# The second half takes W1's chunks in the order 2, 3, 4, 1, and layer 2's parameters are requested and worked a chunk later

### Which function is being tuned?

```python
h = jnp.einsum('bdc,cid->bci', x, W1) + b1[None]
h = (h - m1[None]) * (g1[None] * jax.lax.rsqrt(v1 + EPS)[None]) + be1[None]
h = jax.nn.relu(h)
y = jnp.einsum('bci,cdi->bcd', h, W2) + b2[None]
y = (y - m2[None]) * (g2[None] * jax.lax.rsqrt(v2 + EPS)[None]) + be2[None]
w = jax.nn.sigmoid(jnp.transpose(y, (0, 2, 1)))
```

### Which lines change?

In the second half's squeeze phase step j works feature chunk (j + 1) mod 4, both of x and of W1. So its first three chunks are loaded back from DRAM, the first of them behind x's first tile of that half, and W1's chunk 0 is loaded raw during step 2 and prepared in step 2's second tile; four of its lots lie in `spread`, once that is stored. No lot of W1 is scaled or transposed around the change of halves (`LEAD` 8 becomes 0). The 20 requests for layer 2's parameters (32 KB each) move from between the first half's second x tile to behind chunk 1's first x tile; their arithmetic moves from chunk 0's second tile and chunk 1's first to chunk 1's first alone. The delayed store of `spread` moves from the second half's step 0, second tile, to step 1, first tile.

```diff
-    LEAD = (LOT, RAW * LOT)
+    LEAD = (LOT, 0)
+        def slice_of(half, phase, j):
+            return (j + 1) % CHUNKS if half > 0 and phase == 0 else j
         def is_loaded(half, phase, j):
-            return half > 0 and (phase, j) in KEPT
+            return half > 0 and (phase, slice_of(half, phase, j)) in KEPT
+        def kept_number(half, phase, j):
+            return KEPT.index((phase, slice_of(half, phase, j)))
...
-            if half == 0 and phase == 0 and j > 0 and q >= RAW:
+            if phase == 0 and j > 0 and q >= RAW:
                 return RAW + MORE + q - RAW
...
+                if half > 0 and home >= RAW + MORE:
+                    for p in range(PIECES):
+                        sp.wait_ge(last_stored[p], 16 * half)
...
                 load_x(0, 0, LAST_T, p)
-                for k in range(5):
-                    sp.dma_start(prm2[k][p * PAIRS:(p + 1) * PAIRS]...,
-                                 layer2[k][:, bass.ts(p, P)]...).then_inc(params_loaded[1], 16)
...
                     for p in range(PIECES):
                         load_x(half, j + 1, 0, p)
                         load_lots(half, 0, j + 1, RAW + p, RAW + p + 1)
-                    if half == 0 and j == 1:
-                        sp.wait_ge(bn2_worked, 1)
-                        sp.dma_start(kept_rows[:, :], prm2[0]).then_inc(rows_kept, 16)
+                    for k in range(CHUNKS if half + j == 0 else 0):
+                        for n in range(5):
+                            sp.dma_start(prm2[n][k * PAIRS:(k + 1) * PAIRS]...,
+                                         layer2[n][:, bass.ts(k, P)]...).then_inc(params_loaded[1], 16)
...
                             load_x(half + 1, 0, t, p)
+                        if t == 0 and is_loaded(half + 1, 0, 0):
+                            for p in range(PIECES):
+                                load_kept(0, 0, p)
...
                     def of_first_tile(g):
                         rest_of_first(g)
+                        if half == 0 and j == 1 and g == 8:
+                            root(2, prm2[5])
                         store_kept_early(half, j, g)
+                        if half > 0 and j == 1 and g % SPAN == 1:
+                            store(half - 1, LAST_J, LAST_T, g // SPAN)
...
-                        if first and half == 0 and g == 5:
-                            root(2, prm2[5])
-                        if first and half > 0 and g >= GROUPS - 2 * PIECES and g % 2 == 1:
-                            store(half - 1, LAST_J, LAST_T, (g - LAST_G) // 2 + PIECES - 1)
...
-                        if half == 0 and t == LAST_T and g % 2 == 1:
-                            layer2_step(g // 2)
...
-                            if half == 0 and t == 0 and g % 2 == 1:
-                                layer2_step(GROUPS // 2 * j + g // 2)
+                            if half == 0 and j == 1 and t == 0 and g > 5:
+                                layer2_step(g - 6)
```

More of the change, by code:

```diff
@@ L203, in piece, with kept_piece @@
             return slice(p * SPAN * BANK, (p + 1) * SPAN * BANK)
-        def kept_piece(phase, j, p):
-            n = KEPT.index((phase, j)) * C * P + p * SPAN * BANK
+        def kept_piece(number, p):
+            n = number * C * P + p * SPAN * BANK
             return kept_w[:, n:n + SPAN * BANK]
@@ L246, in load_x @@
                 sp.dma_start(x_tile(half, t)[:, p * n:(p + 1) * n, :],
-                             x[row:row + P, bass.ds(j * P + p * n, n), :]).then_inc(x_loaded[t], 16)
+                             x[row:row + P, bass.ds(slice_of(half, 0, j) * P + p * n, n), :]).then_inc(x_loaded[t], 16)
             def load_lot(half, phase, j, q):
@@ L259, in load_lot @@
                 c = slice(q * LOT * GC, (q + 1) * LOT * GC)
+                if half > 0 and home >= RAW + MORE:
+                    for p in range(PIECES):
+                        sp.wait_ge(last_stored[p], 16 * half)
                 if phase == 0:
-                    sp.dma_start(raw[home][:, :, :], W1[c, :, bass.ts(j, P)].rearrange("c i d -> i c d")
+                    sp.dma_start(raw[home][:, :, :], W1[c, :, bass.ts(slice_of(half, 0, j), P)].rearrange("c i d -> i c d")
                                  ).then_inc(raw_loaded[home], 16)
@@ L295, in load_kept @@
             def load_kept(phase, j, p):
-                n = KEPT.index((phase, j))
+                n = kept_number(1, phase, j)
                 sp.wait_ge(kept_stored[p], 16 * (n + 1))
-                _, phase_before, j_before = before_chunk(1, phase, j)
-                sp.wait_ge(group_made, products(1, phase_before, j_before, LAST_T, (p + 1) * SPAN - 1))
-                sp.dma_start(wt[:, piece(p)], kept_piece(phase, j, p)).then_inc(kept_loaded[p], 16)
+                sp.wait_ge(group_made, products(*before_chunk(1, phase, j), LAST_T, (p + 1) * SPAN - 1))
+                sp.dma_start(wt[:, piece(p)], kept_piece(n, p)).then_inc(kept_loaded[p], 16)
             def load_rows(half, pair):
@@ L325, in _ @@
                         load_lots(half, 0, j + 1, RAW + p, RAW + p + 1)
-                    if half == 0 and j == 1:
-                        sp.wait_ge(bn2_worked, 1)
-                        sp.dma_start(kept_rows[:, :], prm2[0]).then_inc(rows_kept, 16)
+                    for k in range(CHUNKS if half + j == 0 else 0):
+                        for n in range(5):
+                            sp.dma_start(prm2[n][k * PAIRS:(k + 1) * PAIRS].rearrange("c (two d) -> c two d", two=2),
+                                         layer2[n][:, bass.ts(k, P)].rearrange("(c two) d -> c two d", two=2)
+                                         ).then_inc(params_loaded[1], 16)
                     if j == 2:
@@ L336, in _ @@
                         load_x(half, j + 1, LAST_T, p)
+                    if half == 0 and j == 1:
+                        sp.wait_ge(bn2_worked, 1)
+                        sp.dma_start(kept_rows[:, :], prm2[0]).then_inc(rows_kept, 16)
                 if is_loaded(half, 1, 0):
@@ L457, in weights_ready @@
                 elif g % SPAN == 0:
-                    pe.wait_ge(kept_loaded[g // SPAN], 16 * (KEPT.index((phase, j)) + 1))
+                    pe.wait_ge(kept_loaded[g // SPAN], 16 * (kept_number(half, phase, j) + 1))
             def squeeze_tile(half, j, t, turn_next, between):
@@ L510, in rest_of_first @@
                 def rest_of_first(g):
-                    if LEAD[half] <= g + AHEAD < GROUPS:
+                    if LEAD[half] <= g + AHEAD < GROUPS and not is_loaded(half, 0, 0):
                         prep(half, 0, 0, g + AHEAD, prep_bank)
@@ L587, in store_kept @@
                 act.wait_ge(prep_copied, items(0, phase, j, (p + 1) * SPAN - 1))
-                act.dma_start(kept_piece(phase, j, p), wt[:, piece(p)]).then_inc(kept_stored[p], 16)
+                act.dma_start(kept_piece(KEPT.index((phase, j)), p), wt[:, piece(p)]).then_inc(kept_stored[p], 16)
             def store_kept_early(half, j, g):
@@ L854, in _ @@
                         first = LEAD[half] // LOT + g // LOT
-                        if t == 0 and g % LOT == 0 and first < LOTS:
+                        if t == 0 and g % LOT == 0 and first < LOTS and not is_loaded(half, 0, 0):
                             scale1(half, 0, first)
```

### What did one profiled run look like?

How to read it: one execution, slowest core, us unless ns; L and a number is a source line. 1 busy time by engine, 2 the same in 40 slices (tenths; PEclk the granted TensorE clock), 3 DMA queues, 4 the chain that set the end, 5 groups by cost and what they waited for, 6 DMA issues and landing times.

```text
span 707.2 us, 14794 instructions
## 1 busy us (share of the span) xinstructions
PE 667.3 (94%) x5892; PEld 661.2 (93%) x5892; DVE 492.8 (70%) x828; ACT 412.5 (58%) x612; POOL 412.3 (58%) x322
## 2 busy tenths in 40 slices
PE   2989999999998999999999999899999999999992
PEld 1979999999998999999998999899999999999992
DVE  2559967576474789898966655455558889898972
ACT  1546546546676766666665544344467666667662
POOL 1758787788798527270605688688888716271200
PEclk9999999999999999999999999999999999999997
DMA  9899998999948859898999889868884749898587
GB/s 318 250 292 352 325 343 318 367 345 314 359 154 293 269 211 387 339 393 312 350 394 373 330 312 413 344 222 333 291 349 156 239 167 386 336 393 320 225 335 296
DMA packets 98084, 221.08 MB, mean 313 GB/s; under 512 B 5664, under 2 KB 77024, under 8 KB 77536
## 3 DMA queue, kind: packets, MB, share of 16 engines
q1 hardware_dynamic: 86256, 136.14, 55.8%
q10 hardware_dynamic: 11760, 83.99, 29.6%
HBM read 136.09 MB, written 84.02 MB: 311 GB/s over the span
## 4 chain that ended last, share of the span: by engine, by line
PE 78%; DMA 11%; DVE 3%; POOL 2%; ACT 1%; SPq 1%; issue 1%; ACTq 0%; POOLq 0%
PE bank L486 28%; PE bank L472 26%; PE bank L434 13%; PE bank L450 11%; DMA raw<-L_rec_W 5%; DMA slot<-r_x 4%; DVE raw L746 2%; DMA out<-slot 2%; POOL packed L382 1%; DVE h L737 1%; POOL raw L370 1%; SPq L246 1%; ACT h L604 0%; ACT wt L583 0%; POOL packed_third L382 0%
## 5 line engine op out<-in xcount | busy, mean ns | idle before, releaser
L472 PE MATMUL bank<-turned,wt 128*128 128x128 f32 x2048 | 274.8, 278 | 3.1 <-ACT turned L567 2.4
L472 PEld LDWEIGHTS bank<-turned,wt 128*128 128x128 f32 x2048 | 252.1, 194 | 5.3 <-ACT turned L567 4.3
L382 POOL COPY packed<-slot 128x512 f32<-128x512 f32 x168 | 196.7, 1175 | 90.8 <-PE bank L434 46.1
L486 PE MATMUL bank<-wt,h 128*128 128x128 f32 x2048 | 246.0, 275 | 0.0
L486 PEld LDWEIGHTS bank<-wt,h 128*128 128x128 f32 x2048 | 237.0, 192 | 0.0
L567 ACT ACTIVATE turned<-bank 128x512 f32<-128x512 f32 x256 | 152.2, 595 | 117.2 <-PE bank L434 117.0
L737 DVE TENSOR_TENSOR h<-bank,h 128x512 f32<-128x512 f32 x192 | 132.1, 691 | 112.8 <-PE bank L472 112.8
L583 ACT ACTIVATE wt<-bank 128x512 f32<-128x512 f32 x192 | 113.6, 596 | 106.6 <-PE bank L450 99.3
L790 DVE TENSOR_TENSOR slot<-bank,spread 128x512 f32<-128x512 f32 x224 | 153.7, 690 | 28.2 <-PE bank L486 25.8
L610 ACT ACTIVATE slot<-slot 128x1024 f32<-128x1024 f32 x112 | 115.3, 1052 | 42.0 <-DVE slot L790 41.4
L370 POOL TENSOR_TENSOR raw<-raw,s2t 128x1024 f32<-128x1024 f32 x40 | 75.4, 1901 | 79.0 <-DMA raw<-L_rec_W 79.0
(11 more groups left out here) (57 smaller groups left out, 203.2 us busy)
## 6 DMA issues: line engine op xcount, KB each, us to landing
slot<-r_x SPq DMA_DIRECT2D x64, 1024.0 KB, 10.2
out<-slot ACTq DMA_DIRECT2D x56, 1024.0 KB, 7.8
raw<-L_rec_W SPq DMA_DIRECT2D x80, 256.0 KB, 6.7
kept_w<-wt ACTq DMA_DIRECT2D x16, 1024.0 KB, 5.9
wt<-kept_w SPq DMA_DIRECT2D x16, 1024.0 KB, 4.8
raw<-L_rec_W SPq DMA_DIRECT2D x28, 512.0 KB, 10.0
out<-spread ACTq DMA_DIRECT2D x8, 1024.0 KB, 7.5
spread<-L_rec_W SPq DMA_DIRECT2D x12, 512.0 KB, 12.0
```

Of the source, the lines that this page charges most:

```text
L382: nc.gpsimd.tensor_copy(packed_of(half, j, t, g)[:, :, :], x_tile(half, t)[:, :, g * GC:(g + 1) * GC].rearrange("p d c -> p c d")).then_in ...
L472: mm = nc.tensor.matmul(mm_bank[g % MM_BANKS][:, c * P:(c + 1) * P], wt_c[:, g * GC + c, :], turned[g % 2][:, c, :], start=True, stop=True)
L486: mm = nc.tensor.matmul(mm_bank[g % MM_BANKS][:, c * P:(c + 1) * P], h[:, g * GC + c, t * P:(t + 1) * P], wt_c[:, g * GC + c, :], start=Tr ...
```

### How fast was the old version?

| | us |
|---|---|
| time, median of 3 (lowest to highest) | 702.93 (701.14 to 705.29) |
| the profiled execution: time, span | 708.95, 707.2 |
| PE busy (share of the span) | 667.3 (94%) |
| DVE, ACT, POOL busy | 492.8, 412.5, 412.3 |
| DMA | 221.08 MB, mean 313 GB/s |
| chain of waits, by engine | PE 78%, DMA 11%, DVE 3%, POOL 2% |

### What was predicted before the run?

The prediction took TensorE to bound the kernel with its work unchanged, so only stalls were summed: 702.9 - 1.7 (parameters) - 3.7 (store) + 2.5 (change of halves) = 700.0 us, range 696 to 705.5 us.

### Faster or slower?

The edit cost 2.2% of the run time.

The changed kernel takes 718.88 us (median of 6, 715.77 to 722.43) against 703.42 us (median of 6, 701.14 to 705.29): ratio 1.022, 95% interval 1.0186 to 1.0254. That is 15.5 us more, where the prediction had 700.0 us.

What follows compares the result with a forecast made beforehand.

Steps and rivals of the forecast that it cites:

- the later parameters: Start: fifteen parameter requests (0.49 MB) no longer ahead of the last lot of W1's first chunk; gain 1.7 us.
- the later store: Second half, step 1: with `spread` stored later and over a tile, x's second tile lands in time; gain 3.7 us.
- a cost of 2.5 us at the change of halves: Change of halves: idle time of some 5 us in place of losses of 2 to 3 us; cost 2.5 us.
- only moves: Whole kernel: raw preparation of W1's chunk 0 changes place, transposes and products stay the same in number; only stalls are summed.
- 5 us of idle time: Change of halves: TensorE done at about 373 us, first kept piece landing near 379 us; some 5 us idle.
- 1.7 us for the same thing: Second half, step 1: clock loss charged behind TensorE's 2.0 us stop, part of the later store's 3.7 us gain.
- are gone (5 us): Change of halves: 2 MB of raw lots no longer ahead of x save 5 us, against 1.3 us for a larger piece.
- The forecast of 379 us: Change of halves: the first 1 MB kept piece, in the raw lot's place behind x, lands near 379 us.
- strongest way to end slower: Change of halves: x and first piece no earlier, near 384 us; TensorE stands 11 us, its clock falls; about 708 us.

### Why was the prediction wrong?

The prediction was 700.0 us: a gain of 1.7 us for the later parameters, a gain of 3.7 us for the later store and a cost of 2.5 us at the change of halves. Measured were 718.88 us against 703.42 us. Each of the three terms failed, two of them in sign.

**The main cause: 64 transposes moved to where they cost their full time.** The prediction held that TensorE bounds the kernel and that preparing W1's chunk 0 "only moves", so that only stalls count. The number of instructions is indeed the same. But the change took 64 transposes (7.1 us) out of the change of halves, where the DMA is full (421 to 431 GB/s in the changed kernel), and waits and half clock of as much took their place: the stretch from the first expand phase to the request for step 1's kept weights took 172.20 us before and 172.24 us after. It put the transposes into the third squeeze step, where TensorE hardly waits (0.1 us idle from 480 to 540 us), and there they cost their full time: the stretch from the request for step 2's kept weights to the second expand phase went from 101.57 to 108.83 us, 7.3 us more. No run leaves the transposes alone out of the kernel before, so that they were hidden there behind the transfers is read from these two equal stretches and not tried by itself.

**The change of halves was forecast as a cost of 2.5 us; its losses grew by 7.1 us.** They were 2.0 us before (the forecast had 2 to 3) and are about 9.1 us after, where the forecast had 5 us of idle time and nothing else. The idle time was sized about right: TensorE waited 2.75 us for x's first tile and 3.07 us for the first piece of kept weights, 5.8 us. The term that the sum left out is the half clock behind such a stop: the granted clock was 0.50 and 0.58 from 375 to 385 us (0.50 is the 1.2 GHz level, 1.00 the 2.4 GHz level), and that cost about 3 us, though the prediction had charged 1.7 us for the same thing behind a stop of 2.0 us elsewhere.

A premise of the idle time failed too. The kept piece was to come 3.7 us sooner than the raw lot whose place it took, since 2 MB of raw lots "ahead of x are gone (5 us)". Those lots had all landed before x's first request went out. GpSimd's scaling of the four and SyncE's requests for x in the kernel before (start us, us, what):

```profile
343.53 7.46 POOL L370 TENSOR_TENSOR raw<-raw,s1t 128x1024 f32<-128x1024 f32 x4 [2.13 <-DMA raw<-L_rec_W]
...
351.20 13.12 SPq L246 DMA_DIRECT2D slot<-r_x  x4
```

So x came no sooner, its requests going out 113.25 and 113.24 us after the first expand phase began, before and after. From the same mark the raw lot landed after 144.75 us and the kept piece after 142.9 us, 1.9 us sooner; why that much is open. The forecast of 379 us and the measured 378.3 us look closer than they are, as the changed kernel's trace reached its first expand phase 2.5 us earlier.

The transfers bound the place in one more way, which the prediction did not look at: x's second tile is queued behind all 4 MB of the reload and landed 19.4 to 19.7 us after its request. In the changed kernel it did not hold TensorE back, but had TensorE been over 1.2 us sooner, it would have. With 54 idle transposes in this stop alone the clock stayed at 1.00, x's second tile came 162.93 us after the expand phase's start as it had without them (162.94 us), the stretch of 172.24 us was 171.02 us, and the time was 719.4 us, with 705.3 us for the kernel before run beside it: no gain shows that is clear of noise. So the clock's fall by itself could be won back for 1.2 us at most. With the reload left out alone (so that the step works with old weights) the kernel took 713.2 us, beside the same 705.3 us, and the same stretch took 167.53 us: 3.1 us less waiting and 1.6 us less half clock.

**The later store of `spread`, forecast as a gain of 3.7 us, cost 5.6 us.** The store (4 MB) had been seen to delay an x tile in the kernel before, and the prediction took it that a later store, spread over a tile, would let that tile through. Its arithmetic left the bytes out. In the changed kernel the store's four pieces leave from 425.4 to 441.3 us, all between the request for that x tile at about 425 us and its landing: x, the store and the last kept piece are 9.4 MB (nine pieces of 1024 KB), which take 22 us at 425 GB/s, while the tile's 16 groups last 21.3 us at 1.33 us each. The x tile landed after 23.04 us in place of 16.10, and TensorE stood for 6.3 us in place of 2.0. Where the store had begun before (417 us) the DMA ran at 188 to 216 GB/s once it was gone. The move thus took 4 MB out of a stretch with room and put them into a full one. With the store put back alone the changed kernel took 713.7 us; with the store moved alone in the kernel before, 709.5 us against 703.6. Of the 5.6 us, 4.3 us are longer idling and the other 1.3 us more half clock. All of the half clock behind this stop, a part of which the kernel before had too, cost 2.7 us: with 50 idle transposes in the stop the stretch between the requests for step 1's and step 2's kept weights took 49.30 us in place of 52.03.

The Trainium skill, DMA: Bandwidth & Descriptors, section Issuing engines are not separate DMA queues, states that transfers started by different engines run on the same 16 DMA engines and interleave. The trace agrees: with the store, issued by ScalarE, moved alone, a load issued by SyncE landed after 22.85 us in place of 16.10. The Trainium skill, TensorE: Matmul & The Clock Gate, section HAM oscillation — how this bites in real kernels, describes waits for a DMA that leave TensorE to start cold. The trace agrees for both stops, where the clock went from 1.00 to 0.50 with 5.8 and 6.3 us of idleness.

**The later parameters, forecast as a gain of 1.7 us, gained nothing.** Moved alone they gave 706.5 us against 703.6, ratio 1.002 (0.9994 to 1.0045). The wait for a raw weight lot from which the gain was read belongs to one execution, which took 5.5 us more than the median and in which TensorE was busy 7.52 us from 40 to 50 us; another execution of the same first half has TensorE busy 9.85 of those 10 us, with the requests at their old place. On the other side stands a cost the prediction did not look at: the steps of VectorE for these parameters, of which the longest took 1.7, 1.2 and 1.2 us, now stand between the groups of one tile that leaves VectorE 0.64 us a group. TensorE idled 2.5 us from 90 to 110 us.

**The sum.** 7.3 us of transposes and 5.6 us of the store are 12.9 of the 15.5 us; the other 2.6 us lie in the first half. The parameters alone gave 2.9 us by the medians, 1.4 us by the ratio, with 0 inside its interval. How much of the first half's 2.6 us is VectorE's steps and how much the difference between executions is not settled. The prediction's strongest way to end slower, 708 us, had x come no earlier and the clock fall, both of which happened; but it had the kept piece late as well and TensorE standing for 11 us, which did not (5.8 us), and it looked at the change of halves alone. That the idle time there was forecast within 1 us was partly luck, as one of the premises behind it failed.

### What carries over to other kernels?

In this kernel TensorE work was hidden in a stretch that the transfers bound and cost its full time elsewhere; before moving such work, find for both places what the engine waits for last. For each stop that a change makes, price the clock behind it as well as the wait, and look for the transfer that comes due next: it limits what can be won back. For each move of a load or a store, count all the bytes between the request of the next tile and the time it is due, on every queue, and hold them against the rate of full rows; "later" is only better where the DMA has room. A wait of 2 us in one profiled execution that is 5 us over the median is first looked for in a second execution.

### What did the runs show of the hardware?

- Idle transposes in a stop of 6.3 us held the clock at 1.00 and bought 2.7 us. In a stop of 5.8 us, with the next x tile due behind it, they bought 1.2 us at most.
- Behind gaps of about 2 us the clock did not always fall. Behind an idle time of 2.0 us the next stretches had 0.87 and 0.79, behind 2.3 us 0.66, but behind 2.5 us in another run 1.00. With a gap of 1.65 us left in a filling the next 5 us had 0.66, with one of 1.36 us in another run 1.00.
- Two executions of the same code reached the first expand phase after 231.28 and 237.95 us, 6.7 us apart, while two later stretches agreed within 0.01 us (172.19 and 172.20; 101.57 and 101.57). Six executions with the later parameters reached it after 234.77 to 237.67 us.
